# A second mixture of experts computed on sorted pairs of token and expert instead of on every token for every expert

**Profile.** One profiled execution on the slowest core, in us unless ns is written; L12 is line 12 of the kernel. 1 busy time (PEld: TensorE's weight loads), 2 busy tenths in 40 slices (PEclk: granted clock), 3 DMA queues, 4 the chain that ended last, 5 costly groups with the idle time before them and its releaser, 6 DMA issues. The chain is left out here.

```text
span 447.5 us, 8385 instructions
## 1 busy us (share of the span) xinstructions
PE 419.6 (94%) x3119; PEld 318.2 (71%) x3119; DVE 322.2 (72%) x638; ACT 243.2 (54%) x568; POOL 169.9 (38%) x172
## 2 busy tenths in 40 slices
PE   7998899789999899999999987998999999999996
PEld 4693677568885588878788854676777777777786
DVE  5857689774646788888988877773896676766733
ACT  2521567418203488998888922354555566455630
POOL 4217999520002795223000016200555556645600
PEclk9999599988999989999999999999999999999999
DMA  7100000000000664000000003000420220200001
GB/s 253 63 1 1 0 3 1 1 1 1 1 0 19 155 147 106 2 1 4 0 3 2 1 6 137 1 0 0 144 70 1 71 70 2 72 0 1 0 1 48
DMA packets 8201, 15.59 MB, mean 35 GB/s; under 512 B 1376, under 2 KB 3936, under 8 KB 8032
## 3 DMA queue, kind: packets, MB, share of 16 engines
q1 hardware_dynamic: 8016, 14.64, 11.2%
q10 hardware_dynamic: 144, 0.41, 0.3%
HBM read 9.80 MB, written 0.52 MB: 23 GB/s over the span
## 5 line engine op out<-in xcount | busy, mean ns | idle before, releaser
L422 POOL TENSOR_TENSOR fal<-probT,fah 128x512 fp32r<-128x512 f32 x48 | 63.3, 1318 | 75.8 <-ACT fah L550 75.8
L510 ACT ACTIVATE probT<-ps,snm 128x512 f32<-128x512 f32 (+3 forms) x128 | 66.2, 528 | 14.7 <-DVE snm L826 14.6
L565 ACT ACTIVATE sg<-ps 128x512 f32<-128x512 f32 x64 | 38.1, 596 | 62.4 <-PE ps L261 62.2
L259 PE MATMUL ps<-xnTh,fwh 128*128 128x512 f32 x128 | 54.6, 427 | 0.8 <-DVE probT L926 0.2
L924 DVE TENSOR_TENSOR probT<-sg,ps 128x512 f32<-128x512 f32 x48 | 32.9, 685 | 30.5 <-ACT sg L565 27.8
L1229 PE MATMUL ps<-khead,reps 96*128 96x368 f32 (+4 forms) x224 | 51.2, 328 | 3.3 <-POOL khead L395 1.0
L326 POOL TENSOR_SCALAR vare<-mv 128x4 f32<-128x4 f32 x12 | 2.7, 228 | 135.3 <-DVE mv L589 135.2
L826 DVE TENSOR_REDUCE snm<-ps 128x2 f32<-128x512 f32 (+2 forms) x64 | 51.3, 822 | 1.7
L261 PE MATMUL ps<-xnTh,fwl 128*128 128x512 f32 x128 | 51.1, 399 | 0.0
L260 PE MATMUL ps<-xnTl,fwh 128*128 128x512 f32 x128 | 51.1, 399 | 0.0
L1229 PEld LDWEIGHTS ps<-khead,reps 96*128 96x128 f32 x224 | 38.5, 198 | 11.8 <-issue 5.8
(11 more groups left out here) (213 smaller groups left out, 868.2 us busy)
## 6 DMA issues: line engine op xcount, KB each, us to landing
fw<-in_fgu SPq DMA_DIRECT2D x8, 512.0 KB, 3.8
reps<-qhigh SPq DMA_DIRECT2D x16, 128.0 KB, 2.4
fw<-in_fdn SPq DMA_DIRECT2D x8, 256.0 KB, 4.1
w<-in_w SPq DMA_DIRECT2D x1, 1024.0 KB, 8.9
kreps<-xnTh SPq DMA_DIRECT2D x16, 64.0 KB, 2.0
reps<-qlow SPq DMA_DIRECT2D x8, 128.0 KB, 2.4
wts<-in_wts SPq DMA_DIRECT2D x1, 520.0 KB, 7.2
x<-in_x SPq DMA_DIRECT2D x2, 256.0 KB, 3.2
```

The costliest lines, as they stand in the source:

```text
L259: pe.matmul(dst, lh, rh, start=start, stop=False)
L422: pool.tensor_tensor(fal[:, k % 2, i], fa[:, k % 2, i], fah[:, k % 2, i].bitcast(F32), ALU.subtract).then_inc(f_al, 1)
L510: last = act.activation(sprob[:, par, j, at:at + w], ps[:, 2 * par + j, at:at + w], ACT.Exp, bias=snm[:, par, m + j:m + j + 1], accum_out= ...
L565: act.activation(sg[:, n_ % 2], ps[:, 2 * (n_ % 2)], ACT.Silu).then_inc(f_s, 1)
```

**Old kernel.**

| | us |
|---|---|
| median of 3 runs (range) | 446.5 (446.41 to 450.61) |
| the profiled execution | 449.3 |
| its span in the profile | 447.5 |
| gate products of the second mixture start | 287.2 to 288.8 |
| last second-layer product of the mixture starts | 443.4 |
| PE, DVE, ACT, POOL busy, share of the span | 94%, 72%, 54%, 38% |

**Computes.**

```python
def _L1_ffn_ref(hidden_states, conf_w, conf_b, gate_w, up_w, down_w, wealth):
    E, K = (8, 2)
    x = hidden_states                                  # (2, 512, 128)
    confidences = jax.nn.sigmoid(jnp.einsum('bsh,eh->bse', x, conf_w) + conf_b)
    bids = confidences * wealth
    top_bids, selected_experts = jax.lax.top_k(bids, K)
    routing_weights = jax.nn.softmax(top_bids, axis=-1)
    combine = jnp.sum(jax.nn.one_hot(selected_experts, E, dtype=x.dtype) * routing_weights[..., None], axis=2)

    def ffn(gw, uw, dw):                               # (512, 128), (512, 128), (128, 512)
        g = jnp.einsum('bsh,ih->bsi', x, gw)
        u = jnp.einsum('bsh,ih->bsi', x, uw)
        return jnp.einsum('bsi,hi->bsh', jax.nn.silu(g) * u, dw)
    expert_out = jax.vmap(ffn)(gate_w, up_w, down_w)
    return jnp.einsum('ebsh,bse->bsh', expert_out, combine)
...
x = x + _L1_ffn_ref(_layernorm(x, axis=-1), ...)
```

**Modification.** Each token makes 2 pairs of token and expert, 2,048 in all. The program ranks the pairs by expert on the chip: matmuls with a triangular matrix and with ones count the pairs ahead of each, each expert is rounded up to whole tiles of 128 rows, and there are always 23 tiles. Two lists of row numbers come out of 16 more matmuls. The normalized tokens are written to DRAM; for each tile GpSimd fetches 128 rows by an indirect transfer, TensorE turns them, both layers run in plain float32 with 13 products of 128 x 128 x 128, VectorE applies the share, and GpSimd scatters the rows to DRAM by a second indirect transfer. All eight experts' weights (6 MB) are loaded once; for each tile VectorE reads the expert's number into a register and copies its first-layer weights (128 x 1024) into one of two buffers, and ScalarE does the same with the second-layer weights (128 x 512). After all scatters the two rows of each token are read back and added to x. The split into high and low parts is gone.

```diff
+NQ = B * NC
+ROUTED = 2 * B * T
+TILES = (ROUTED + E * (P - 1)) // P
+GB, YB = 4, 4
...
+        tokens = nc.dram_tensor("tokens", (NQ * P, D), F32).ap()
+        routed = nc.dram_tensor("routed", (ROUTED + TILES * P, D), F32).ap()
...
-        fw = sb("fw", [P, 2, 3 * I1])
-        fwh = sb("fwh", [P, 2, 3 * I1], F32R)
-        fwl = sb("fwl", [P, 2, 3 * I1], F32R)
-        sg = sb("sg", [P, 2, T])
-        fa = probT
-        fah = sb("fah", [P, 2, NI, T], F32R)
-        fal = sb("fal", [P, 2, NI, T], F32R)
-        combT1 = sb("combT1", [P, T], F32R)
-        pick1 = sb("pick1", [P, E, P], F32R)
+        wall = sb("wall", [P, E, 3 * I1])
+        wt = sb("wt", [P, 2, 3 * I1])
+        xg = sb("xg", [P, GB, D])
+        xgT = sb("xgT", [P, 2, P])
+        sg = sb("sg", [P, 2, NI * P])
+        fa = sb("fa", [P, 2, NI, P])
+        yt = sb("yt", [P, YB, D])
+        back = sb("back", [P, B, 2, NC, D])
+        place = sb("place", [P, 2 * NQ, P])
...
+                sp.wait_ge(s_on[1], 1)
                 for e in range(E):
-                    if e >= 2:
-                        sp.wait_ge(f_wl, parts_before(e - 1))
-                    if e == 2:
-                        sp.wait_ge(f_y, B)
-                    sp.dma_start(fw[:, e % 2, 0:2 * I1], d["fgu"][:, e]).then_inc(d_f[e % 2], 16)
-                    sp.dma_start(fw[:, e % 2, 2 * I1:], d["fdn"][:, e]).then_inc(d_f[e % 2], 16)
+                    sp.dma_start(wall[:, e, 0:2 * I1], d["fgu"][:, e]).then_inc(d_f, 16)
+                    sp.dma_start(wall[:, e, 2 * I1:], d["fdn"][:, e]).then_inc(d_f, 16)
+                for i in range(YB):
+                    sp.wait_ge(d_y[i], 16 * ((TILES - 1 - i) // YB + 1))
+                for b in both:
+                    for k in range(2):
+                        at = (k * B + b) * T
+                        sp.dma_start(back[:, b, k], routed[at:at + T].rearrange("(c p) d -> p c d", p=P)).then_inc(d_back[b], 16)
...
-                for n_ in range(SPLIT0, SPLIT1):
-                    k, i = divmod(n_, NI)
-                    pool.wait_ge(f_ah, n_ - SPLIT0 + 1)
-                    if k >= 4:
-                        pool.wait_ge(f_y, k - 1)
-                    pool.tensor_tensor(fal[:, k % 2, i], fa[:, k % 2, i], fah[:, k % 2, i].bitcast(F32),
-                                       ALU.subtract).then_inc(f_al, 1)
+                for b in both:
+                    pool.wait_ge(xn_ready[b], 6 * NC)
+                pool.dma_start(tokens.rearrange("(q p) d -> p q d", p=P), xn[:, :, :, :].rearrange("p b c d -> p (b c) d")).then_inc(d_tok, 16)
+                pool.wait_ge(d_tok, 16)
+                pool.wait_ge(f_rows, after("f_rows"))
+
+                def fetch(k):
+                    if k >= GB:
+                        pool.wait_ge(t_t, k - GB + 1)
+                    pool.indirect_dma_start(xg[:, k % GB], None, tokens[:, :],
+                                            bass.IndirectOffsetOnAxis(ap=from_row[:, k:k + 1], axis=0)).then_inc(d_g[k % GB], 16)
+
+                for k in range(GB):
+                    fetch(k)
+                for k in range(TILES):
+                    if k + GB < TILES:
+                        fetch(k + GB)
+                    pool.wait_ge(t_ye, k + 1)
+                    pool.indirect_dma_start(routed[:, :], bass.IndirectOffsetOnAxis(ap=to_row[:, k:k + 1], axis=0),
+                                            yt[:, k % YB], None).then_inc(d_y[k % YB], 16)
...
+                def down_weights(k):
+                    if k == 0:
+                        act.wait_ge(f_own, after("f_own"))
+                        act.wait_ge(d_f, 32 * E)
+                    if k >= 2:
+                        act.wait_ge(t_y, k - 1)
+                    e = act.value_load(owner[0:1, k:k + 1], min_val=0, max_val=E - 1)
+                    act.activation(wt[:, k % 2, 2 * I1:], wall[:, bass.ds(e, 1), 2 * I1:].rearrange("p e n -> p (e n)"),
+                                   ACT.Copy).then_inc(t_w2, 1)
+
+                def turned_tokens(k):
+                    act.wait_ge(t_t, k + 1)
+                    if k >= 2:
+                        act.wait_ge(t_u, k - 1)
+                    act.activation(xgT[:, k % 2], ps[:, 6 + k % 2, 0:P], ACT.Copy).then_inc(t_xt, 1)
+
+                down_weights(0)
+                turned_tokens(0)
+                for k in range(TILES):
+                    if k + 1 < TILES:
+                        turned_tokens(k + 1)
+                    act.wait_ge(t_g, k + 1)
+                    if k >= 2:
+                        act.wait_ge(t_a, k - 1)
+                    act.activation(sg[:, k % 2], ps[:, 2 * (k % 2)], ACT.Silu).then_inc(t_s, 1)
+                    if k + 1 < TILES:
+                        down_weights(k + 1)
...
+                chosen().then_inc(f_sel, 1)
+
+                for k in range(2):
+                    last = dve.tensor_scalar(ranked[:, k], rank_, float(k), None, ALU.is_equal)
+                link(last)
+                link(dve.tensor_tensor(slotted[:, 1], lg_, ranked[:, 1], ALU.mult))
+                dve.tensor_reduce(top, lg_, AX.X, ALU.max)
+                link(dve.tensor_reduce(second[:, :], slotted[:, 1], AX.X, ALU.add))
+                dve.tensor_tensor(second[:, :], second[:, :], top, ALU.subtract).then_inc(f_bs, 1)
...
+                link(dve.tensor_tensor(where[:, :, :], over_tiles(sorted_[:, :]), over_tokens(C["tiles"]), ALU.is_equal))
+                dve.tensor_tensor(mine[:, 0], where[:, :, :], over_tiles(value[:, :]), ALU.mult).then_inc(f_mine, 1)
+                for i in range(2 * NQ):
+                    dve.tensor_scalar(place[:, i], C["count"], inside[:, i:i + 1], None, ALU.is_equal).then_inc(f_put, 1)
...
+                link(dve.tensor_tensor(to_row[:, :], ps[:, 6, 0:TILES], C["spare"], ALU.add))
+                dve.tensor_scalar(from_row[:, :], to_row[:, :], NQ * P - 1, None, ALU.bitwise_and).then_inc(f_rows, 1)
...
+                def first_weights(k):
+                    if k == 0:
+                        dve.wait_ge(d_f, 32 * E)
+                    if k >= 2:
+                        dve.wait_ge(t_u, k - 1)
+                    e = dve.value_load(owner[0:1, k:k + 1], min_val=0, max_val=E - 1)
+                    dve.tensor_copy(wt[:, k % 2, 0:2 * I1], wall[:, bass.ds(e, 1), 0:2 * I1].rearrange("p e n -> p (e n)"))\
+                        .then_inc(t_w1, 1)
+
+                def shared(k):
+                    dve.wait_ge(t_y, k + 1)
+                    if k >= YB:
+                        dve.wait_ge(d_y[k % YB], 16 * (k // YB))
+                    dve.tensor_scalar(yt[:, k % YB], ps[:, 4 + k % 2, 0:D], share[:, k:k + 1], None, ALU.mult).then_inc(t_ye, 1)
+
+                first_weights(0)
+                first_weights(1)
+                dve.wait_ge(f_parts, after("f_parts"))
+                dve.tensor_copy(share[:, :], ps[:, 7, 0:TILES]).then_inc(f_share, 1)
+                dve.wait_ge(f_share, after("f_share"))
+                for k in range(TILES):
+                    dve.wait_ge(t_s, k + 1)
+                    dve.wait_ge(t_u, k + 1)
+                    if k >= 2:
+                        dve.wait_ge(t_y, k - 1)
+                    dve.tensor_tensor(fa[:, k % 2].rearrange("p i t -> p (i t)"), sg[:, k % 2], ps[:, 2 * (k % 2) + 1],
+                                      ALU.mult).then_inc(t_a, 1)
+                    if k + 2 < TILES:
+                        first_weights(k + 2)
+                    if k:
+                        shared(k - 1)
+                shared(TILES - 1)
+                for b in both:
+                    dve.wait_ge(d_back[b], 32)
+                    xs = x[:, b]
+                    link(dve.tensor_tensor(xs, xs, back[:, b, 0], ALU.add))
+                    dve.tensor_tensor(xs, xs, back[:, b, 1], ALU.add).then_inc(x_ready[b], 1)
...
+                pe.wait_ge(f_sel, after("f_sel"))
+                sel_rows = sel[:, :, :, :].rearrange("p b c e -> p (b c) e")
+                for q in range(NQ):
+                    last = pe.matmul(ps[:, 5, 0:E], ones[:, :], sel_rows[:, q], start=(q == 0), stop=(q == NQ - 1))
+                last.then_inc(f_tot, 1)
+                pos = ps[:, 7, 0:NQ * E].rearrange("p (q e) -> p q e", e=E)
+                pe.matmul(pos, C["earlier"], sel_rows, start=True, stop=False)
+                for q in range(NQ - 1):
+                    last = pe.matmul(pos[:, q + 1:], ones[:, :], sel_rows[:, q:q + 1].broadcast_to([P, NQ - 1 - q, E]),
+                                     start=False, stop=(q == NQ - 2))
+                last.then_inc(f_pos, 1)
+                pe.wait_ge(f_mine, after("f_mine"))
+                for i in range(2 * NQ):
+                    pe.wait_ge(f_put, i + 1)
+                    last = pe.matmul(ps[:, 6, 0:TILES], place[:, i], mine[:, 0, i], start=(i == 0), stop=(i == 2 * NQ - 1))
+                last.then_inc(f_row, 1)
...
+                def turn_tokens(k):
```

(222 more changed lines are left out.)

97 lines of the change are left out of this document (8 added, 89 removed).

**Estimate beforehand.** The prediction took TensorE to bound the second mixture before, and VectorE to do most in the loop after. First tile near 311 us, loop 85 us to 396 us, end about 17 us: 413 us, with waits 415 us, range 388 to 455 us.

**Outcome.** The kernel now needs 8.6% less time.

The changed kernel takes 409.8 us (median of 4 runs, 407.1 to 410.5), the kernel before 447.0 us beside it: a ratio of 0.914, interval 0.908 to 0.921, so 37.2 us less. The profiled execution took 410.5 us, its span is 408.3 us. In the two traces the second mixture, from its first gate product to the end, fell from 160.3 us (287.2 to 447.5) to 124.3 us (284.0 to 408.3).

The account below looks back on a forecast made before the run.

Parts of the forecast that it names:

- fewer products on TensorE: Second mixture: TensorE is the bound, some 155 us; the change leaves 23 tiles of 13 products, 35 us.
- TensorE is then no longer the limit of the loop: Expert loop: 13 products a tile at 0.117 us each, 1.5 us a tile, so TensorE stops limiting.
- VectorE and a register load as the pace: Expert loop: VectorE does most, register load allowed 0.7 to 1 us; 3.7 us a tile, 85 us, to 396 us.
- 22 us of routing: Ahead of the experts: VectorE steps, two rounds of small products and a fetch; first tile starts near 311 us.
- the rival that GpSimd sets the pace: Loop: 46 indirect transfers at 3 us, or register loads, pace it; 6 us a tile, about 467 us; slower's chance 0.12.
- the end: After the loop: last scatter, read-back, four additions of 0.69 us and the store, about 17 us.

**Why the prediction came out right, and where three of its steps were wrong.**

The forecast was 415 us, in a range of 388 to 455 us; 409.8 us were measured. The main cause is as forecast: TensorE's products bound the second mixture before, and the change runs far fewer. Three of its steps were wrong: two set the loop's pace by the wrong engine and made it 16 us too long, one made the routing 17 us too short, and that they nearly cancel is luck.

**Main cause: fewer products on TensorE.** Before, TensorE worked 154.3 us from the first expert product to the last. Sorted, 23 tiles of 128 rows take 68.9 us, 65.6 of them busy. That this is what the time hangs on was tested: with each tile's first-layer products run twice and nothing else changed, some 41 us of products more, the kernel took 446.9 us in place of 409.8, and TensorE was busy 105.9 of 106.2 us of the loop. Of the 85.4 us won there, 40.0 us were given back ahead of the loop and 9.4 us after it (13.5 us against 4.1 us), which leaves 36.0 us of the mixture's 160.3 us.

**Wrong: "TensorE is then no longer the limit of the loop", at 1.5 us a tile.** The price was taken from a row that counts 128 instructions in 15.0 us, and read as 128 products. Those second layers are 64 products (4 calls of 16): a plain float32 product stands as two instructions. Right is 25 instructions a tile (8 and 4 products at two each, and the turn), 2.79 us, and 64 us for 23 tiles. The term came out at little more than half, so another engine was sought as the limit.

**Wrong: VectorE and a register load as the pace, at 3.7 us a tile and 85 us.** The steps that the forecast named for VectorE, the product, the share, the copy and the load, add up to 2.4 to 3.4 us by its own bounds, so 3.7 us lay above them with no reason given. VectorE is busy 1.72 us a tile. The copy of 1,024 elements took 0.695 us, the low end of the bounds given, and the load for which 0.7 to 1 us was allowed leaves 0.07 us between the product and the copy. The loop took 68.9 us, 16 us less than forecast, and TensorE set it.

**Wrong: 22 us of routing.** From the last gate product to the first tile's turn 38.9 us passed (287.0 to 325.9). The VectorE steps were not too small: five at 0.69 us and forty at up to 0.34 us are 17 us, and VectorE was busy 16.0 us from 285 to 322 us. What was left out is TensorE's own time at half its clock. The granted clock was 0.50 from 284.0 to 324.5 us, the ranking products took 7.0 us, the 32 instructions of each of two placements 7.0 us, and 20 products on constant data, written in the change and left out of the sum, 7.3 us more. With constant products added in TensorE's waits of the routing and the 20 dropped, the same stretch took 23.1 us (288.7 to 311.8), the ranking products 3.7 us, each placement 3.65 to 3.75 us, and the kernel 399.0 us. Of those 15.8 us, 7.2 us are the dropped products.

The kernel before saw the clock fall at the same place. Two stretches of its trace (stretch, length, then PE, PEld, DVE, ACT and POOL busy with the number of instructions, the granted clock, the share of the DMA engines and GB/s):

```profile
289.00:293.00 4.00, 4.00 (x12) 3.19 (x13) 3.00 (x8) 2.25 (x4) 0.00 (x0) 0.59 0.01 4
293.00:296.00 3.00, 3.00 (x15) 1.89 (x14) 1.66 (x3) 0.89 (x2) 0.00 (x0) 1.00 0.00 0
```

There the expert products came next, and the clock was back at 292.5 us. In the changed kernel the ranking comes next, for which TensorE first waits 5.5 us on VectorE, and the clock stayed down for some 40 us. The Trainium skill, "TensorE: Matmul & The Clock Gate", section "What's actually happening", says that a gate halves the array's 2.4 GHz when it has been idle and that activity releases it. The rows agree with the two levels, 0.50 and 1.00 of full speed. They do not show that idling brought the fall: it came while TensorE was at work, and its only gaps between 278 and 284 us were 0.54 and 0.49 us. What brings the clock down at this place stays open. Dropping only the 20 products gave 404.3 us: the clock then came back during the loop's first two tiles, and the loop was 1.8 us longer.

**Nearly right: the rival that GpSimd sets the pace.** It was priced at 3 us for each indirect transfer; they took 1.0 to 1.1 us, and 0.30 us passed ahead of each, 2.66 us a tile against TensorE's 2.79 us. So it lost, but barely. With three of four second-layer products left out, 15.4 us of work, the loop fell only by 5.6 us, and TensorE waited 9.0 us for fetched rows; with the scatter replaced by a plain transfer as well, it fell to 50.1 us and the kernel to 389.2 us (with either edit the output is no longer the mixture's). In the changed kernel itself the scatter costs little: with the plain transfer alone the loop took 64.7 us in place of 68.9, and the kernel 406.4 us.

**About right: the end.** 17 us were forecast from the last product, 13.5 us measured; the last scatter was issued at 395.9 us and the read-back at 398.3 us, and the first addition waited for the read-back until 402.3 us.

The sum by measured terms is 287.0 + 38.9 + 68.9 + 13.5 = 408.3 us, the span; by forecast it was 289 + 22 + 85 + 17 = 413 us and 2 us for waits.

**What to carry to other kernels.**

Before a price per product is taken from a row, divide the row's count by the products in the source: a data type can turn one product into several instructions. When work is cut on a bound engine, price what now stands serially ahead of it on that same engine too, at the lower clock if a trace shows the clock falling there: here the ranking and the placements took 21 us at the lower clock and 11 us at the full one. Count warm-up products written in the change as cost: here dropping them won 5.5 us. Compare the new limit with the second one too: here the margin was 0.13 us a tile, and further cuts of products paid a third of their price until the scatter left GpSimd's order.

**What the runs showed that was not expected.**

- The granted clock, once fallen, did not come back while the ranking and placement products ran: it was 0.50 from 314.0 to 318.9 us too, where TensorE was busy 4.90 of 4.90 us, and rose only in the constant products behind them (0.68 from 322 to 326 us, then 1.00).
- In all seven traces of the changed kernel and its variants the clock fell between 280.5 and 288.5 us, with TensorE still at work on the gate's products or on the turns just ahead of them, so before it stood idle for the ranking. With constant products behind the gate it was back by 292 us, and fell again near 298 and 312 us.
- A register load that picks an expert cost VectorE nothing that the loop's rows show: 0.07 us lie between the product and the copy that uses the register.
- How long a fetch occupied GpSimd hung on how it fell against VectorE's weight copy. With no copy beside it, it took 0.95 us (326.47 us); most fetches in the loop overlapped a copy and took 1.05 to 1.08 us (1.06 at 349.29 us). One that began 0.10 us behind a copy took 1.43 us (366.77 us), and one that began together with a copy 0.96 us (342.52 us). With the first layer run twice no fetch of the loop fell beside a copy, and each took 0.95 to 0.96 us. The Trainium skill, "SBUF — State Buffer", section "SBUF: two separate sides", says that GpSimd is locked out of a shared port while VectorE runs such a copy and can't write descriptors. The rows bear out a delay of 0 to 0.5 us beside a copy of 0.69 us, by how the two fall together, and not a stall by the whole copy each time.
